# Slot attention: the 26 rest positions in three strips of rows, and the rests of the three gates side by side in the array

## The diff under test

The rest positions are held three times, in rows 0, 32 and 64 (MS = 96 rows, the rows between them zero). The keys of the rest are copied threefold into kqR, so one score matmul writes all three strips, and VectorE and ScalarE work on 96 rows where they had 26. The rest of the values, vWr, has the values of gate r in the first strip, z in the second, xn in the third, each 256 columns wide. `input_part` gives out the three rests first, each in a strip of its own by `tile_position`, and then the three main parts; the wait for the bank of xn stands ahead of all of them. In the set-up, the values' rest is computed in three strips of columns into bank 6, ScalarE makes the four copies for kqR, and VectorE clears kqR.

```diff
@@ -26,6 +26,7 @@
 G = T // GT
 GB = G // B
 MR = M - P
+MS = 3 * 32
 KM = P + 32
 BM = B * M
 ITERS = 3
@@ -158,9 +159,10 @@
         kvT = carve(2 * C * BM).rearrange("p (w c n) -> p w c n", w=2, c=C)
         kqT = carve(C * BM).rearrange("p (c n) -> p c n", c=C)
         vW = carve(B * 3 * D).rearrange("p (b n) -> p b n", b=B)
-        vWr = carve(B * 3 * D).rearrange("p (b n) -> p b n", b=B)
+        vWr = carve(B * D).rearrange("p (b n) -> p b n", b=B)
         vWs = carve(B * 3 * D).rearrange("p (b n) -> p b n", b=B)
-        vWsr = carve(B * 3 * D).rearrange("p (b n) -> p b n", b=B)
+        vWsr = carve(B * D).rearrange("p (b n) -> p b n", b=B)
+        kqR = carve(C * B * MS).rearrange("p (c b j m) -> p c b j m", c=C, b=B, j=3)
         diag = carve(2 * GN).rearrange("p (q n) -> p q n", q=2)
         sinv_rep = diag[:, 0].rearrange("p (k b n) -> p k b n", k=2, b=B)
         spread = carve(G * GN).rearrange("p (q n) -> p q n", q=G)
@@ -1667,7 +1669,7 @@
                     if b == 0:
                         pool.wait_ge(h_ready, it * 8 + 8)
                     pool.tensor_tensor(vWs[:, b], vW[:, b], sinv[:, 0, b:b + 1].broadcast_to([P, 3 * D]), ALU.mult)
-                    pool.tensor_tensor(vWsr[0:MR, b], vWr[0:MR, b], sinv[0:MR, 1, b:b + 1].broadcast_to([MR, 3 * D]),
+                    pool.tensor_tensor(vWsr[0:MS, b], vWr[0:MS, b], sinv[0:MS, 1, b:b + 1].broadcast_to([MS, D]),
                                        ALU.mult).then_inc(vws_ready, 1)
                 for q in range(G - 1):
                     squares(it + 1, q)
@@ -1749,15 +1751,21 @@
             pe.wait_ge(c_kv_copied, 4)
             half = 3 * D // 2
             for b in range(B):
-                for k, (lo, n) in enumerate(((0, P), (P, MR))):
-                    j = b * 2 + k
-                    if j >= 2:
-                        pe.wait_ge(*context_copied.at("vw", j - 1))
-                    for h in range(2):
-                        for c in range(C):
-                            ins = pe.matmul(bank[4 + 2 * k + h][0:n, 0:half], kvT[:, 1, c, b * M + lo:b * M + lo + n],
-                                            wih[:, c, h * half:(h + 1) * half], start=(c == 0), stop=(c == C - 1))
-                    ins.then_inc(context_summed.sem, 1)
+                if b:
+                    pe.wait_ge(*context_copied.at("vw", 1))
+                for h in range(2):
+                    for c in range(C):
+                        ins = pe.matmul(bank[4 + h][:, 0:half], kvT[:, 1, c, b * M:b * M + P],
+                                        wih[:, c, h * half:(h + 1) * half], start=(c == 0), stop=(c == C - 1))
+                ins.then_inc(context_summed.sem, 1)
+                if b:
+                    pe.wait_ge(*context_copied.at("vw", 2))
+                for c in range(C):
+                    for j in range(3):
+                        ins = pe.matmul(bank[6][32 * j:32 * j + MR, 0:D], kvT[:, 1, c, b * M + P:(b + 1) * M],
+                                        wih[:, c, j * D:(j + 1) * D], start=(c == 0), stop=(c == C - 1),
+                                        tile_position=(0, 32 * j))
+                ins.then_inc(context_summed.sem, 1)
             for g in range(GB, G):
                 turn_group(pe, 0, g)
 
@@ -1803,10 +1811,11 @@
                     if q == 3:
                         pe.wait_ge(scores_scaled, it * 8 + 2)
                     b = q // GB
-                    for dst, lo, n in ((main, 0, P), (rem, P, MR)):
+                    for dst, keys0 in ((main, [kqT[:, c, b * M:b * M + P] for c in range(C)]),
+                                       (rem[0:MS], [kqR[:, c, b].rearrange("p j m -> p (j m)") for c in range(C)])):
                         for c in range(C):
-                            ins = pe.matmul(dst[0:n, :], kqT[:, c, b * M + lo:b * M + lo + n],
-                                            hT[:, c, q * GN:(q + 1) * GN], start=(c == 0), stop=(c == C - 1))
+                            ins = pe.matmul(dst, keys0[c], hT[:, c, q * GN:(q + 1) * GN], start=(c == 0),
+                                            stop=(c == C - 1))
                     ins.then_inc(scores_ready, 1)
 
                 def gate_block(k, cols, w, rhs, start, stop, between):
@@ -1835,15 +1844,20 @@
                 def input_part(q, o, between=iter(())):
                     j, b = 2 * q + o, q // GB
                     n0 = (q % GB) * GN
-                    e = [e_main[:, b, n0:n0 + GN], e_rem[0:MR, b, n0:n0 + GN]]
                     pe.wait_ge(attn_ready, it * G + q + 1)
                     if o == 0 and q % GB == 0:
                         pe.wait_ge(vws_ready, it * B + b + 1)
-                    for k, gate in (("r", 0), ("z", 1), ("xn", 2)):
-                        if k == "xn" and j >= 1:
-                            pe.wait_ge(gate_read["xn"], it * 8 + j)
+                    if j >= 1:
+                        pe.wait_ge(gate_read["xn"], it * 8 + j)
+                    for gate, k in enumerate(("r", "z", "xn")):
+                        rows = slice(32 * gate, 32 * gate + MR)
+                        pe.matmul(bank[dict(r=5, z=6, xn=7)[k]][:], vWsr[rows, b, o * P:(o + 1) * P],
+                                  e_rem[rows, b, n0:n0 + GN], start=(k == "xn"), stop=False,
+                                  tile_position=(32 * gate, 0))
+                    for gate, k in enumerate(("r", "z", "xn")):
                         cols = slice(gate * D + o * P, gate * D + (o + 1) * P)
-                        gate_block(k, cols, [vWs[:, b], vWsr[0:MR, b]], e, k == "xn", True, between).then_inc(gate_done[k], 1)
+                        gate_block(k, cols, [vWs[:, b]], [e_main[:, b, n0:n0 + GN]], False, True,
+                                   between).then_inc(gate_done[k], 1)
 
                 def row_sums(q):
 
@@ -2117,18 +2131,26 @@
                 copy_turned(act, 0, g, hT[:, :, g * GN:(g + 1) * GN])
             for o in range(C):
                 act.wait_ge(*context_summed.at("kq", o + 1))
+                if o == 0:
+                    act.wait_ge(c_rms, 1)
+                for b in range(B):
+                    act.activation(kqR[:, o, b, :, 0:MR],
+                                   bank[2 + o][:, b * M + P:(b + 1) * M].unsqueeze(1).broadcast_to([P, 3, MR]), ACT.Copy,
+                                   scale=vec0[:, SLOTW, o:o + 1])
                 act.activation(kqT[:, o], bank[2 + o][:, 0:BM], ACT.Copy, scale=vec0[:, SLOTW, o:o + 1]).then_inc(context_copied.sem, 1)
             half = 3 * D // 2
             for b in range(B):
-                for k, (dst, n) in enumerate(((vW, P), (vWr, MR))):
-                    act.wait_ge(*context_summed.at("vw", b * 2 + k + 1))
-                    act.activation(dst[0:n, b, 0:half], bank[4 + 2 * k][0:n, 0:half], ACT.Copy)
-                    act.activation(dst[0:n, b, half:], bank[5 + 2 * k][0:n, 0:half], ACT.Copy).then_inc(context_copied.sem, 1)
+                act.wait_ge(*context_summed.at("vw", b * 2 + 1))
+                for h in range(2):
+                    ins = act.activation(vW[:, b, h * half:(h + 1) * half], bank[4 + h][:, 0:half], ACT.Copy)
+                ins.then_inc(context_copied.sem, 1)
+                act.wait_ge(*context_summed.at("vw", b * 2 + 2))
+                act.activation(vWr[0:MS, b], bank[6][0:MS, 0:D], ACT.Copy).then_inc(context_copied.sem, 1)
             for g in range(GB, G):
                 copy_turned(act, 0, g, hT[:, :, g * GN:(g + 1) * GN])
 
         def slot_iterations_scalar(act):
-            act.wait_ge(c_rms, 2)
+            act.wait_ge(c_rms, 3)
             with act.Fori(0, ITERS) as it:
                 def copy_spread(q):
                     act.wait_ge(spread_ready, it * 8 + q + 1)
@@ -2138,8 +2160,8 @@
                     act.wait_ge(max_ready, it * B + b + 1)
                     act.activation(e_main[:, b], e_main[:, b], ACT.Exp, bias=mneg[:, 0, b:b + 1], scale=D ** -0.5,
                                    accum_out=ssum[:, 0, b:b + 1]).then_inc(exp_ready, 1)
-                    act.activation(e_rem[0:MR, b], e_rem[0:MR, b], ACT.Exp, bias=mneg[0:MR, 1, b:b + 1], scale=D ** -0.5,
-                                   accum_out=ssum[0:MR, 1, b:b + 1]).then_inc(exp_ready, 1)
+                    act.activation(e_rem[0:MS, b], e_rem[0:MS, b], ACT.Exp, bias=mneg[0:MS, 1, b:b + 1], scale=D ** -0.5,
+                                   accum_out=ssum[0:MS, 1, b:b + 1]).then_inc(exp_ready, 1)
 
                 def gates(q, o):
                     j = 2 * q + o
@@ -2300,6 +2322,7 @@
 
 
         def context_slots_vector(dve):
+            dve.memset(kqR[:], 0.0).then_inc(c_rms, 1)
             dve.wait_ge(w0_loaded, 6 * 16)
             ch = Chain(dve, sem("ctx_steps"))
 
@@ -2347,23 +2370,23 @@
                     dve.wait_ge(scores_ready, it * G + q + 1)
                     dve.wait_ge(spread_copied, it * 8 + q + 1)
                     take_wait(dve)
```

(10 more changed lines are left out.)

## What the kernel has to compute

```python
Pn = rmsnorm(P, input_norm_w)                  # P: the context, (2, 154, 256)
k_proj = Pn @ Wk.T
v_proj = Pn @ Wv.T
for _ in range(3):
    sn = rmsnorm(slots, slot_norm_w)           # slots: (2, 1024, 256)
    q_proj = sn @ Wq.T
    scores = einsum('bkd,bmd->bkm', q_proj, k_proj) * SCALE
    attn = softmax(scores, axis=-2)            # over the 1024 slots
    attn = attn / (sum(attn, axis=-1) + EPS)   # over the 154 positions
    updates = einsum('bkm,bmd->bkd', attn, v_proj)
    slots = gru_cell(updates, slots, wih, whh, bih, bhh)   # gates r, z, n
```

## Where the time went without the edit

| what | value |
|---|---|
| time, median of 3 runs | 1643.76 us (1641.41 to 1651.66) |
| profiled execution: its time | 1653.95 us |
| profiled execution: its span | 1652.2 us |
| TensorE busy (PE), share of the span | 1384.3 us, 84% |
| weight loads (PEld) | 771.8 us, 47% |
| VectorE (DVE) | 774.0 us, 47% |
| ScalarE (ACT) | 438.3 us, 27% |
| GpSimd (POOL) | 295.5 us, 18% |
| mean granted clock of TensorE, 1 being full | 0.877 |
| TensorE busy, 77 to 465 us (the iterations) | 378.56 of 388 us, clock 0.96 |
| VectorE busy there | 184.06 us |
| ScalarE busy there | 81.15 us |

### One profiled run, no edit

How to read it: one execution, slowest core, us unless ns; L and a number is a source line. 1 busy time by engine, 2 the same in 40 slices (tenths; PEclk the granted TensorE clock), 3 DMA queues, 4 the chain that set the end, 5 groups by cost and what they waited for, 6 DMA issues and landing times.

```text
span 1652.2 us, 18832 instructions
## 1 busy us (share of the span) xinstructions
PE 1384.3 (84%) x6042; PEld 771.8 (47%) x6043; DVE 774.0 (47%) x2121; ACT 438.3 (27%) x840; POOL 295.5 (18%) x310
## 2 busy tenths in 40 slices
PE   5999999999934789999998829999768668899983
PEld 3433334333423334444443516777545425588762
DVE  7372381284187434645464412222266442355446
ACT  2212221122104234444443303333222210133320
POOL 2110010010012100000000030111111643055550
PEclk9899999999767869999997859999876579999997
DMA  9999990000000000000000480111207412155436
GB/s 316 338 338 326 334 284 0 0 0 0 0 22 29 1 0 1 1 1 1 4 26 1 154 314 30 32 32 32 73 17 249 166 67 77 53 158 156 147 114 254
DMA packets 136659, 171.35 MB, mean 104 GB/s; under 512 B 8464, under 2 KB 124944, under 8 KB 136464
## 3 DMA queue, kind: packets, MB, share of 16 engines
q1 hardware_dynamic: 126992, 143.81, 28.0%
q0 software_dynamic: 9600, 26.65, 4.4%
HBM read 68.11 MB, written 102.32 MB: 103 GB/s over the span
## 4 chain that ended last, share of the span: by engine, by line
PE 66%; DVE 14%; issue 7%; ACT 4%; DMA 2%; another core or an unknown queue 2%; SPq 2%; POOL 1%; DVEq 0%; ACTq 0%; POOLq 0%
PE psum L1817 16%; PE psum L1202 5%; PE psum L1186 5%; PE psum L1985 5%; PE psum L878 3%; PE psum L990 3%; PE psum L2041 3%; DVE arena L2556 2%; PE psum L2018 2%; PE psum L1774 2%; PE psum L1971 2%; PE psum L2065 2%; PE psum L1007 2%; PE psum L1808 2%
## 5 line engine op out<-in xcount | busy, mean ns | idle before, releaser
L1817 PE MATMUL psum<-arena 128*128 128x512 f32 (+1 forms) x576 | 299.3, 649 | 0.3
L1817 PEld LDWEIGHTS psum<-arena 128*128 128x128 f32 (+1 forms) x576 | 98.4, 195 | 166.2 <-issue 163.4
L2556 DVE TENSOR_REDUCE arena<-psum 128x4 f32<-128x616 f32 x128 | 102.1, 798 | 128.9 <-PE psum L1985 127.6
L1985 PE MATMUL psum<-arena 32*128 32x308 f32 x512 | 114.1, 525 | 24.2 <-DVE arena L2556 22.9
L1130 POOL DMA_INDIRECT ys<-xnT,arena x96 | 92.1, 959 | 136.7 <-DVE xnT L1096 112.8
L2151 ACT ACTIVATE arena<-psum,arena 128x512 f32<-128x512 f32 x72 | 49.1, 686 | 240.7 <-PE psum L1817 231.3
L2265 ACT ACTIVATE arena<-psum 128x2048 f32<-128x2048 f32 x40 | 75.0, 1875 | 79.3 <-PE psum L2022 60.7
L1202 PE MATMUL psum<-arena,xn 128*128 x384 | 88.6, 385 | 2.0 <-ACT xn L1248 2.0
L990 PE MATMUL psum<-arena,xn 128*128 x384 | 88.4, 383 | 1.9 <-ACT xn L1041 0.9
L1186 PE MATMUL psum<-arena,side 128*128 x192 | 88.3, 604 | 1.0 <-ACT side L1241 0.6
L1985 PEld LDWEIGHTS psum<-arena 32*128 32x128 f32 x512 | 42.6, 203 | 93.2 <-DVE arena L2556 62.0
(11 more groups left out here) (391 smaller groups left out, 2230.4 us busy)
## 6 DMA issues: line engine op xcount, KB each, us to landing
xs<-zeros SPq DMA_DIRECT2D x8, 8576.0 KB, 59.9
arena<-in_W SPq DMA_DIRECT2D x16, 1024.0 KB
xn<-xs SPq DMA_DIRECT2D x96, 134.0 KB
arena<-in_gate_up SPq DMA_DIRECT2D x4, 2048.0 KB
arena<-ys SPq DMA_DIRECT2D x4, 2048.0 KB, 15.0
arena<-in_down SPq DMA_DIRECT2D x4, 1024.0 KB
xs<-zeros SPq DMA_DIRECT2D x1, 3120.0 KB, 16.8
side<-xs SPq DMA_DIRECT2D x24, 130.0 KB
```

Source lines behind the costliest of these rows:

```text
L1817: ins = pe.matmul(bank[dict(hn=4, r=5, z=6, xn=7)[k]][:], lhs[:, cols], r, start=(start and n == 0), stop=(stop and n == len(w) - 1))
L1985: ins = pe.matmul(bank[4 + i][:, 0:2 * M].rearrange("p (h m) -> p h m", h=2), qhT[rows, n % 3, c, t * P:(t + 1) * P], keys[rows, l, c, b, ...
L2556: dve.tensor_reduce(neg[:, n % 2, t, 2 * pair:2 * pair + 2, 2 * c:2 * c + 2], psum[:, 4:6, 0:2 * M].rearrange("p b (h m) -> p b h m", h=2) ...
```

## A guess before measuring

TensorE was taken to set the pace in the slot iterations. 24 blocks win 34 to 53 us, the early wait loses 5, the set-up is about even: 38 us less, 1606 us, between 1590 and 1628.

## Timing with the edit

The edit saved 3.9% of the run time.

| what | before | after |
|---|---|---|
| time, median | 1647.71 us (4 runs) | 1585.68 us (1581.25 to 1587.24, 4 runs) |
| ratio | 1 | 0.9612, 95% interval 0.9574 to 0.9650 |
| profiled execution: its time, its span | 1653.95, 1652.2 us | 1585.52, 1583.8 us |
| up to the first gate matmul (the set-up) | 77.3 us | 76.0 us |
| first gate matmul to the first transpose of the finished slots (the slot iterations) | 383.3 us | 317.3 us |

The change saves 62 us, some 4%. Some executions are slower as a whole at a lower granted clock; the ratios leave them out, but the profiled execution of the kernel before is one of them, so the two spans lie 68.4 us apart. Of these, 66.0 lie in the slot iterations.

What follows compares the result with a forecast made beforehand.

Steps and rivals of the forecast that it cites:

- TensorE sets the pace there, and what it saves goes through to the end.: Slot iterations' gate matmuls: TensorE busy 299.3 us, idle 0.3 us before them; VectorE and ScalarE have room.
- A rest costs as much as a main, and alternating costs 0.19 us more for each.: Block's input part: six alternating matmuls at 1.05 us, 6.3 us; 128-row matmuls following each other take 0.86 us each.
- Three rests in strips cost 1.3 us at the pace of other 32-row matmuls, 2.1 us if one holds back the next, and 0.2 us more for the change of form.: Block's input part: with three mains at 2.6 us, a block takes 4.1 to 4.9 us, 1.4 to 2.2 less.
- The early wait for the bank of xn loses 5 us.: Block's start: all rests wait for VectorE's reading of the xn bank, losing 1.5 to 2 us an iteration, 5 in all.
- The set-up comes out even.: Set-up: four small added ScalarE copies and shorter ones for the values' rest, together about even.
- their 34 to 53: Slot iterations: 24 blocks, 8 in each of 3 iterations, each 1.4 to 2.2 us shorter, win 34 to 53 us.

## Looking back

### Why the prediction was wrong

The prediction was 1606 us, 38 us less, with 1590 to 1628 as its range. Measured were 1585.68 us, 62 us less than the 1647.71 us before. The direction and the mechanism were right, the size was not, and the time lies 4 us below the range.

The main cause of the gain: a block (512 tokens and half of the features) has a matmul over 128 context rows, the main, and one over the other 26, the rest, for each of three gates. The three rests, which ran one after another with a main between them, now stream at once in three strips of rows. Three rests with the change of form cost 1.06 us; before, each of them cost 1.05 us and made the main behind it cost 1.05 in place of 0.86. A block is 2.48 us shorter, and 24 blocks 59.5 us. Two runs share this out. With the rests put ahead of the mains, but all in one strip, the slot iterations were 18.6 us shorter at the full clock (the stage's time less half of what the trace's clock records give at the half clock in it): that is what fewer changes of form are worth. With the strips kept, but rest and main alternating as before, they were only some 4 us shorter, and the loads of two rests stood 2.1 us apart as before. It needs both: strips, and nothing of 128 rows between them.

Step by step:

- **TensorE sets the pace there, and what it saves goes through to the end.** Right: it waited for 6.7 us of the 383 in that stage before, and what came later took 1191.6 us before and 1190.5 us after. That the two are so close is luck in part: over all the profiles the later part took 1183 to 1203 us.
- **A rest costs as much as a main, and alternating costs 0.19 us more for each.** Right: in one strip, one behind another, rests load 0.43 us apart, 0.86 us a matmul, and two changes of form stand where there were six. The Trainium skill, TensorEngine Tiling (Array Packing), "Key Properties", says that changing the tiling mode drains TensorE. The rows agree in that a change costs time: 1.05 us where 128 and 26 rows alternate, 0.86 where they do not.
- **Three rests in strips cost 1.3 us at the pace of other 32-row matmuls, 2.1 us if one holds back the next, and 0.2 us more for the change of form.** This is the step that failed. They cost 1.06 us with the change of form, so the block's input part is about 3.8 us and not 4.1 to 4.9, and the block wins 2.48 us and not 1.4 to 2.2. The 1.3 us are six times 0.21 us, the busy time of a later layer's 32-row matmuls (L2018, 53.8 us) shared out over its 256 records. Such a price by the record does not hold. Eight of these records make one set of four strips; in 28 of the 32 sets, those at the full clock, a set takes from 1.14 to 1.63 us. Where other matmuls stand between its records, it is long (739.25 to 740.88); where none does, it takes 1.14 us. These are rows of the kernel before:

```profile
739.25 0.70 PE L2018 MATMUL psum<-arena 32*128 32x512 f32 x2
...
739.78 0.67 PE L2018 MATMUL psum<-arena 32*128 32x512 f32 x4
...
740.29 0.59 PE L2018 MATMUL psum<-arena 32*128 32x512 f32 x2
...
904.05 1.14 PE L2018 MATMUL psum<-arena 32*128 32x512 f32 x8 [0.45 <-ACT arena L2265]
```

The six records of the changed kernel's three rests, with nothing between them, take as long as those eight:

```profile
113.03 1.13 PE L1854 MATMUL psum<-arena 26*128 26x512 f32 x6
```

So three strips cost what one matmul costs, 2 x 0.43 = 0.86 us, with 0.2 us for the change of form. Nor does one matmul's second record hold back the next strip: all six loads are done in 0.3 us. The Trainium skill, TensorE: Matmul & The Clock Gate, "Packing small matmuls", says that matmuls in different strips run side by side and gives 3.07 times the speed for four strips of 512 columns. Here three took 1.06 us in place of the 2.77 that they take one behind another in one strip, 2.6 times, the change of form counted in both.

- **The early wait for the bank of xn loses 5 us.** Too small. The wait itself is 6.7 us, 2.2 us in each iteration. And behind each of the three waits the clock falls to the half for some microseconds, at the same places in both profiles of the changed kernel, 13.7 us in all, of which half is lost. With the rests behind the mains, so that this wait goes, no half clock was left in that stage in the one profile taken. Here the first of them, in the changed kernel:

```profile
100.72 2.08 PE L1854 MATMUL psum<-arena 26*128 26x512 f32 x6 [2.24 <-DVE arena L2414]
...
103.75 0.34 PEld L1826 LDWEIGHTS psum<-arena 128*128 128x128 f32 x1 [0.52 <-issue]
...
104.61 0.34 PEld L1826 LDWEIGHTS psum<-arena 128*128 128x128 f32 x1 [0.52 <-issue]
...
107.79 0.19 PEld L1826 LDWEIGHTS psum<-arena 128*128 128x128 f32 x1 [0.28 <-issue]
```

Behind the wait of 2.24 us the loads are 0.86 us apart up to 107 us, then 0.43 again. So 6.7 us are lost in the wait and 6.9 at the half clock behind it. That the wait sets the half clock off is not shown: the kernel before, without this wait, had 13.7 and 34.1 us of it in the stage. With the rests last the waits only moved, from 14.0 us in the stage to 15.9, and the time was 1580.9 against 1581.0 us, the same within an interval of 1.5%.

- **The set-up comes out even.** Wrong, in the good direction: at the full clock it goes from 72.2 and 73.2 us (two profiles) to 69.2 and 68.3, some 4 us. No term of the prediction had this. Most of it is the product of the values with the gates' weights: the change puts the rest's part of it into three strips of columns, and it runs side by side there too. Before, from its start to what follows it, 10.84 us; after, 7.47:

```profile
29.55 10.91 PE L1758 MATMUL psum<-arena 128*128 128x384 f32 x32
40.39 1.09 PE L1625 MATMUL psum<-ident,xn 128*128 128x128 f32 x8
```

```profile
31.14 2.74 PE L1758 MATMUL psum<-arena 128*128 128x384 f32 x8
33.81 1.06 PE L1765 MATMUL psum<-arena 128*26 128x256 f32 x12
...
38.61 1.09 PE L1627 MATMUL psum<-ident,xn 128*128 128x128 f32 x8
```

The rest's score matmuls win too, 0.3 us in each of 12 groups (below). Four of these groups stand in the set-up, and eight in the slot iterations, 2.5 us there, which no term had either.

The sum at the full clock, then: 59.5 for the blocks, less 6.7 for the wait, and 2.5 for the scores, is 55.3 us, against 366.2 - 310.5 = 55.7 measured; with 4 us of set-up 60 us, where the time fell by 62. What is left is within what the clock gives or takes between executions: the kernel before had 34.1 us at half clock in that stage once, and 13.7 another time. What set it off there is open; TensorE had no idle time at those places. Against the 38 us that were forecast, the rests brought 16 us more than the middle of their 34 to 53, scores and set-up 6 to 7 that no term had, and the wait took 2 more.

### What to carry to other kernels

Small matmuls that are left over beside full ones were cheap here only together: in strips of rows, and issued one behind another, with no matmul of another form between them. Their price was then that of one, and one change of form. Before a row's duration is taken from another stage, look at what ran between its records there, and do not share out the time of strips that run side by side over their records. And when a wait is moved to the front of a dense stretch, look at the granted clock behind it beside the wait itself.

### What the runs showed of the hardware

Weights of few columns behave like a change of form too. Weight loads of the rest's score matmuls in the kernel before, 26 columns:

```profile
205.86 0.13 PEld L1808 LDWEIGHTS psum<-arena 128*26 128x26 f32 x2 [0.76 <-issue]
...
206.31 0.10 PEld L1808 LDWEIGHTS psum<-arena 128*26 128x26 f32 x1 [0.33 <-issue]
```

And in the kernel after, 96 columns:

```profile
188.59 0.16 PEld L1817 LDWEIGHTS psum<-arena 128*96 128x96 f32 x1 [0.24 <-issue]
...
189.02 0.16 PEld L1817 LDWEIGHTS psum<-arena 128*96 128x96 f32 x1 [0.27 <-issue]
```

The four records of a group's rest are the same 512 columns wide. With 26 columns the first loads come as a pair with 0.76 us before them, with 96 columns they follow the mains at 0.43 us. From the last main's load to the seventh load behind it 3.32 us pass before (204.91 to 208.23) and 3.01 after (188.16 to 191.17). So the zero rows that were added to have three strips made these matmuls cheaper by 0.3 us a group, not dearer.

Each of the six waits of 2.2 us for the bank of xn, in two executions of the changed kernel, had a stretch at the half clock behind it. In the kernel before, such stretches came without any wait, and in one execution for 34.1 us, in another for 13.7 us.
